# One program block for the blur and the tap stage, with chunk 0 woven into the last blur statistics and four sum buffers for image 1

## What was changed

- The two stages become one program block. Each engine runs its part of stage A and then its part of stage B, without the meeting of all engines between them. Buffers of stage B that share memory with buffers of stage A are guarded by semaphores instead.
- `x1_scale` and `x1_bias` of image 0 are picked during stage A (`pick_image(0)` in step 15), those of image 1 at the end. `affine` is done once for each image: for image 0 ahead of chunk 0, for image 1 after the last chunk's `inverse`.
- On TensorE the last two steps of x1 statistics (two small matmuls each) stand between halves of `forward` and `block_v` of chunk 0. Chunk 0 uses a ring of four PSUM banks, so that the banks of the statistics stay free for them. Chunk 1 is loaded in stage A.
- Image 1 has four buffers for GpSimd's sums instead of two (two more in `xr`). The add of a granule's sum onto DRAM is issued after GpSimd's third addition of the next granule instead of before its first; that of TensorE's sum after the second instead of the first.
- The relu of units 2 and 3 is done in granules 5, 6, 9 and 10 instead of 4, 5, 7 and 8. In the first granule of a unit of image 1, the late tap weights are made ahead of the sums and after the third tap, instead of after the second and the fourth.

```diff
-ACC_RING, SUM_RING, COPY_RING = 2, 2, 4
-OWN_AT, SUM_AT = {3: 3, 4: 3, 5: 1}, {3: 1, 4: 1, 5: 0}
+ACC_RING, SUM_RING, LAST_SUM_RING, COPY_RING = 2, 2, 4, 4
+OWN_AT, SUM_AT = {3: 3, 4: 3, 5: 2}, {3: 1, 4: 1, 5: 3}
-RELU_AT = {1: (1, 0), 2: (1, 1), 4: (2, 0), 5: (2, 1), 7: (3, 0), 8: (3, 1)}
+RELU_AT = {1: (1, 0), 2: (1, 1), 5: (2, 0), 6: (2, 1), 9: (3, 0), 10: (3, 1)}
...
+            @block.tensor
+            def _(pe):
+                mean_over_partitions, var_over_partitions = first.tensor(pe)
+                second.tensor(pe, mean_over_partitions, var_over_partitions)
...
                 load_chunk(sp, x1, xr, chunk_loaded, 0, 0)
+                load_chunk(sp, x1, xr, chunk_loaded, 0, 1)
...
+        for k in range(NS + X1_LAG + 2):
+            slot(k)
+            if k == STEPS + X1_LAG + 3:
+                pick_image(0)
+        pick_image(1)
...
-    WIDE_RING = [RING0, RING0 + 1] + list(range(WV_BANKS))
+    NARROW, NARROW_MM = 4, AT_FIRST["block_t", 0]
+    WIDE_RING = [4, 5, 6, 3, 0, 1, 2]
...
+    def sum_place(g):
+        return g % SUM_RING if g < N_GRAN else (g - N_GRAN + SUM_RING) % LAST_SUM_RING
...
+            else:
+                pe.wait_ge(blur_kept, GPS * (A_STEPS - 1) + n + 1)
+            if n == NARROW_MM:
+                pe.wait_ge(table_done, A_STEPS)
...
-        affine()
-        forward(0, 0)
-        pe.wait_ge(affine_kept, 1)
+        affine(0)
+        mean_over_partitions(A_STEPS + 2)
+        forward(0, 0, (0,))
+        var_over_partitions(A_STEPS + 2)
+        forward(0, 0, (1,))
         pe.wait_ge(weights.wh_built, 1)
         for c in range(CHUNKS):
-            if c < CHUNKS - HELD_V:
+            if c == 0:
+                mean_over_partitions(A_STEPS + 3)
+                block_v(0, c, (0,))
+                var_over_partitions(A_STEPS + 3)
+                block_v(0, c, (1,))
+            elif c < CHUNKS - HELD_V:
                 block_v(0, c)
             block_t(0, c)
...
             inverse(0, c)
+        affine(1)
         block_v(0, CHUNKS - 2)
...
-                        woven = ((D_TAPS[g][1], i, u, LATE[:1]), (D_TAPS[g][3], i, u, LATE[1:]))
+                        tap_weights(i, u, LATE[:1])
+                        woven = ((D_TAPS[g][2], i, u, LATE[1:]),)
...
-            nc.gpsimd.dma_start(out[img, at], sum_p[:, r, :], accum_op=ALU.add).then_inc(sum_stored[r], 16)
+            nc.gpsimd.dma_start(out[img, at], sum_slot(g), accum_op=ALU.add).then_inc(sum_stored[sum_place(g)], 16)
```

More of the change, by code:

```diff
@@ L105 @@
 SETUP = 5
+EARLY_B = KT * BANDS * BR * W + 2 * IRR * CPX + MT * UNITS * BANDS * UPX + CM * (UR + 2) * VP
 def wait_apart(engine, apart, sem, value):
@@ L128, in program, with _, __init__ @@
         with ExitStack() as ctx:
-            stage_a(nc, ctx, sem, ps, x, shifts, mean_a, kern, member_of, x1, x1_scale, x1_bias, weights, sources,
-                    xr, chunk_loaded)
+            first = stage_a(nc, ctx, sem, ps, x, shifts, mean_a, kern, member_of, x1, x1_scale, x1_bias, weights,
+                            sources, xr, chunk_loaded)
         with ExitStack() as ctx:
-            stage_b(nc, ctx, sem, ps, x1, out, x1_scale, x1_bias, weights, xr, chunk_loaded)
+            second = stage_b(nc, ctx, sem, ps, x1, out, x1_scale, x1_bias, weights, xr, chunk_loaded, first)
+            block = ctx.enter_context(nc.Block())
+            @block.sync
+            def _(sp):
+                first.sync(sp)
+                second.sync(sp)
+            @block.tensor
+            def _(pe):
+                mean_over_partitions, var_over_partitions = first.tensor(pe)
+                second.tensor(pe, mean_over_partitions, var_over_partitions)
+            @block.scalar
+            def _(act):
+                first.scalar(act)
+                second.scalar(act)
+            @block.gpsimd
+            def _(pool):
+                first.gpsimd(pool)
+                second.gpsimd(pool)
+            @block.vector
+            def _(dve):
+                first.vector(dve)
+                second.vector(dve)
+class Stage:
+    def __init__(self, sync, tensor, scalar, gpsimd, vector, **shared):
+        self.sync, self.tensor, self.scalar, self.gpsimd, self.vector = sync, tensor, scalar, gpsimd, vector
+        self.shared = shared
 class Weights:
@@ L149, in __init__ @@
         self.bet = sb("bet", [P, MT])
+        self.six = sb("six_t", [P, MT, 2 * UNITS, 6])
+        self.small = sb("small", [P, 19])
+        self.power = sb("power_b", [P, MT])
+        self.xh_affine = sb("xh_affine", [P, 1 + IRR, B])
         self.loaded, self.chain = sem("weights_loaded"), sem("w_chain")
@@ L171, in stage_a @@
     x_in = sb("x_in", [P, X_RING, PAIRS * XP])
+    bands = sb("bands", [P, BAND_RING, GPS, TAPS0, H])
+    band = sb("band", [P, TAPS0, H])
+    shift_m = sb("shift_m", [P, TAPS0, H])
+    w_src = sb("w_src", [P, GR, OQ * 16])
+    w_sign = sb("w_sign", [P, GR, 2, 4])
+    w_term = sb("w_term", [P, 2, 4, OQ * 16])
+    w_sum = sb("w_sum", [P, 2, 4, OQ * 16])
+    w2_mask = sb("w2_mask", [P, TAPS1 * 32])
+    sb("unused", [P, EARLY_B - PAIRS * XP * X_RING - (BAND_RING * GPS + 2) * TAPS0 * H
+                  - GR * (OQ * 16 + 8) - 16 * OQ * 16 - TAPS1 * 32])
     x_out = sb("x_out", [P, OUT_RING, PAIRS * W])
-    shift_m = sb("shift_m", [P, TAPS0, H])
-    band = sb("band", [P, TAPS0, H])
-    bands = sb("bands", [P, BAND_RING, GPS, TAPS0, H])
     kern_b = sb("kern_b", [P, TAPS0, TAPS0])
@@ L183, in stage_a @@
     table_b = sb("table_b", [P, B, STEPS * GPS])
-    pick = sb("pick", [P, B * KT, 2 * CG])
+    pick = sb("pick", [P, KT, 2 * CG])
     six = sb("six", [P, 2 * GPS, 6])
@@ L192, in stage_a @@
     norm_b = sb("norm_b", [P, NORM_RING, GPS])
[L194 to L198, removed]
     const_in = sem("a_const_in")
@@ L220, in stage_a @@
     table_done = sem("table_done")
-    picked = sem("picked")
+    picked, x1_picked = sem("picked"), sem("x1_picked")
     MEAN_BANKS, VAR_BANK = (4, 6), 5
@@ L259, in pipeline, with sync @@
             slot(k)
-    block = ctx.enter_context(nc.Block())
-    @block.sync
-    def _(sp):
+    def sync(sp):
         def load(k):
@@ L298, in _, with scalar @@
                 load_chunk(sp, x1, xr, chunk_loaded, 0, 0)
+                load_chunk(sp, x1, xr, chunk_loaded, 0, 1)
             slot(k, more=k + X_RING < NS)
[L301 to L305, removed]
+    def scalar(act):
         def keep_blur(k, two):
@@ L325, in _, with tensor @@
         pipeline(slot)
-    @block.tensor
-    def _(pe):
+    def tensor(pe):
         def mean_over_partitions(k):
@@ L385, in _, with gpsimd @@
         kernel_sums()
-        pipeline(slot)
-    @block.gpsimd
-    def _(pool):
+        for k in range(NS + BLUR_LAG):
+            slot(k)
+        return mean_over_partitions, var_over_partitions
+    def gpsimd(pool):
         nc.gpsimd.memset(power[:], -0.5).then_inc(setup, 1)
@@ L425, in _, with vector @@
         pipeline(slot)
-    @block.vector
-    def _(dve):
+    def vector(dve):
         CHAIN = 2
@@ L579, in _ @@
         dve.wait_ge(sum_kept, 1)
-        pipeline(slot)
-        dve.wait_ge(table_done, NS)
         n = 0
[L585 to L596, removed]
@@ L599, in stage_b, with pick_image @@
-def stage_b(nc, ctx, sem, ps, x1, out, x1_scale, x1_bias, weights, xr, chunk_loaded):
+        def pick_image(i):
+            nonlocal n
+            of_x1 = rstd[:].rearrange("p b s e -> p (b s) e")[:, X1_LAG + i * STEPS:X1_LAG + (i + 1) * STEPS, GPS:]
+            scales = of_x1.rearrange("p (n t) c -> p n t c", t=2)
+            offsets_x1 = table_b[:, i].rearrange("p (n t c) -> p n t c", t=2, c=CG)
+            chosen = member[:].rearrange("p (n t c) -> p n t c", n=1, t=2).to_broadcast([P, KT, 2, CG])
+            dve.wait_ge(table_done, STEPS * (i + 1))
+            for table, dst in ((scales, x1_scale), (offsets_x1, x1_bias)):
+                nc.vector.tensor_tensor(pick[:].rearrange("p n (t c) -> p n t c", t=2), table, chosen, ALU.mult)\
+                    .then_inc(picked, 1)
+                n += 1
+                dve.wait_ge(picked, n)
+                nc.vector.tensor_reduce(dst[:, i * KT:(i + 1) * KT], pick[:], AX_X, ALU.add).then_inc(picked, 1)
+                n += 1
+                dve.wait_ge(picked, n)
+            dve.sem_inc(x1_picked, 1)
@@ L600, in sb, with stage_b @@
+        for k in range(NS + X1_LAG + 2):
+            slot(k)
+            if k == STEPS + X1_LAG + 3:
+                pick_image(0)
+        pick_image(1)
+    return Stage(sync, tensor, scalar, gpsimd, vector, steps=NS, blur_kept=blur_kept, blurred=blurred,
+                 table_done=table_done, x1_stored=x1_stored, x1_picked=x1_picked)
+def stage_b(nc, ctx, sem, ps, x1, out, x1_scale, x1_bias, weights, xr, chunk_loaded, first_stage):
     def sb(name, shape, dtype=F32):
@@ L612, in stage_b @@
     prod_d = sb("prod_d", [P, D_RING, QM * UPX])
-    xh_affine = sb("xh_affine", [P, 1 + IRR, B])
```

(87 more changed lines are left out.)

## The computation

```python
# x: (16, 512, 64, 64)
def _gn(v, G=32, eps=1e-5):               # group norm, 16 channels a group, no gain
    g = v.reshape(B_, G, C_ // G, H_, W_)
    return ((g - mean(g)) / sqrt(var(g) + eps)).reshape(v.shape)

x = x + conv_ref(_gn(x), kernel)          # layer 0: one 4x4 blur kernel for every channel

# layer 1: y = _gn(x), 64 groups of 8 turned copies (D4 symmetry)
t  = relu(group_norm(d4_1x1(y, w1), gamma, beta, cmid))       # 256 channels
w  = einsum('oi,bighw->boghw', w2, t.reshape(b, cmid, 8, h, w)) + b2
wv = nine taps for each pixel, turned by the group's element
xv = d4_1x1(y, w_v)                                           # 512 channels
out = (wv * unfold_patches(xv, 3)).sum(over the nine taps)
x = x + out
```

## Baseline

| | before |
|---|---|
| time, median of 3 runs | 687.38 us (685.18 to 724.86) |
| the profiled execution's own time | 683.25 us |
| its span, slowest core | 681.3 us (cores 674.4 to 681.3) |
| granted TensorE clock, mean of the cores | 0.964 to 0.974 |
| TensorE matmul busy | 593.2 us (87%) |
| VectorE busy | 476.9 us (70%) |
| GpSimd busy | 440.9 us (65%) |
| ScalarE busy | 334.4 us (49%) |

### Its profile

The page is one execution under the profiler, slowest core; times in us unless marked ns, Lnnn a source line. Parts: engine busy times, 40 slices in busy tenths (PEclk is TensorE's granted clock), DMA queues, the critical chain, the costliest instruction groups (busy, mean ns, idle before and its releaser), DMA issues.

```text
span 681.3 us, 14426 instructions; the slowest of 8 cores (674.4 to 681.3 us)
## 1 busy us (share of the span) xinstructions
PE 593.2 (87%) x5824; PEld 216.6 (32%) x5824; DVE 476.9 (70%) x785; ACT 334.4 (49%) x570; POOL 440.9 (65%) x307
## 2 busy tenths in 40 slices
PE   0699999995999997999999999998887987979864
PEld 0233333333332222333423423432321333323311
DVE  3689999753011020958778697888798989799993
ACT  0133322331677775676576667667525334444331
POOL 0667778855000000597889889986877978778783
PEclk9999999996999997999999999999989888989988
DMA  8989998875424640099887878665678878778877
GB/s 247 337 203 256 257 255 204 185 156 137 116 71 125 144 135 1 5 183 179 167 144 133 184 132 167 113 111 106 122 116 160 142 146 144 143 122 154 134 130 101
DMA packets 115201, 103.28 MB, mean 152 GB/s; under 512 B 71360, under 2 KB 104640, under 8 KB 113088
## 3 DMA queue, kind: packets, MB, share of 16 engines
q1 hardware_dynamic: 106064, 69.34, 39.6%
q0 software_dynamic: 9072, 33.03, 32.8%
HBM read 52.55 MB, written 66.58 MB: 175 GB/s over the span
## 4 chain that ended last, share of the span: by engine, by line
PE 42%; ACT 10%; DMA 8%; POOL 8%; issue 4%; DVE 1%; POOLq 0%; ACTq 0%; DVEq 0%
PE ps L993 14%; PE ps L935 9%; DMA out<-acc 8%; POOL sum_p L1368 7%; PE ps L976 7%; PE ps L925 6%; PE ps L962 3%; PE ps L950 3%; ACT acc L1215 3%; ACT t L1229 2%; ACT acc L1212 2%; ACT val L1203 1%; ACT val L1196 1%; DMA out<-sum_p 1%; ACT xh L1119 1%
## 5 line engine op out<-in xcount | busy, mean ns | idle before, releaser
L1368 POOL TENSOR_TENSOR sum_p<-sum_p,prod_p 128x1024 f32<-128x1024 f32 x115 | 293.3, 2550 | 35.8 <-DVE prod_p L1400 25.7
L1400 DVE TENSOR_TENSOR prod_p<-ps,val 128x1024 f32<-128x1024 f32 x115 | 135.6, 1215 | 37.1 <-POOL sum_p L1368 31.7
L1400 DVE TENSOR_TENSOR prod_d<-ps,val 128x1024 f32<-128x1024 f32 x102 | 118.1, 1213 | 19.3 <-ACT ps L1224 18.6
L993 PE MATMUL ps<-prod_d,base 64*64 64x512 f32 x816 | 104.3, 627 | 19.4 <-ACT val L1203 9.2
L355 PE MATMUL ps<-x_in,bands 64*64 64x512 f32 x1024 | 119.9, 605 | 0.0
L935 PE MATMUL ps<-xh,wh 128*32 128x512 f32 x768 | 89.1, 595 | 4.4 <-ACT t L1140 1.2
L317 ACT ACTIVATE x_out<-ps,norm_b 128x512 f32<-128x512 f32 x64 | 40.5, 684 | 81.8 <-PE ps L355 81.8
L1387 DVE BATCH_NORM_STATS2 six_t<-t 128x6 f32<-128x512 f32 x32 | 19.7, 679 | 80.4 <-ACT t L1140 80.4
L962 PE MATMUL ps<-xm,base 128*32 128x256 f32 (+1 forms) x1024 | 71.2, 415 | 4.8 <-ACT xm L1182 1.8
L976 PE MATMUL ps<-t,w 128*32 128x256 f32 x1152 | 70.2, 392 | 2.5 <-ACT t L1229 2.5
L1212 ACT ACTIVATE acc<-ps 128x512 f32<-128x512 f32 x32 | 19.1, 598 | 95.9 <-PE ps L993 95.9
(11 more groups left out here) (77 smaller groups left out, 632.5 us busy)
## 6 DMA issues: line engine op xcount, KB each, us to landing
x_in<-x SPq DMA_DIRECT2D x16, 1072.0 KB, 8.9
x<-x_out SPq DMA_DIRECT2D x32, 512.0 KB, 6.4
xr<-x SPq DMA_DIRECT2D x64, 256.0 KB, 5.1
out<-x SPq DMA_DIRECT2D x128, 128.0 KB, 5.0
out<-acc POOLq DMA_DIRECT2D x32, 512.0 KB, 6.5
out<-sum_p POOLq DMA_DIRECT2D x31, 512.0 KB, 5.9
w_src<-wsrc SPq DMA_DIRECT2D x1, 384.0 KB, 24.6
w<-w2t SPq DMA_DIRECT2D x1, 288.0 KB, 24.2
```

The costliest lines, as they stand in the source:

```text
L993: mm = nc.tensor.matmul(ps[H2 * side:H2 * side + H2, sums[a], :], same[rows, rows], d_slot(g, tap)[rows, a * HALF:(a + 1) * HALF], start=( ...
L1368: nc.gpsimd.tensor_tensor(total, total, prod_p[:, k % P_RING, :], ALU.add).then_inc(p_added, 1)
L1400: return nc.vector.tensor_tensor(dst.rearrange("p (m r w) -> p m r w", m=count, w=W), taps_of(tap).rearrange("p (m r w) -> p m r w", m=1, ...
```

## Measured

Faster: a run takes 2.9% less time than it did.

The kernel after takes 666.0 us (median of 4 runs, 664.64 to 666.93), beside 686.28 us for the kernel before: a ratio of 0.971, 95% interval 0.968 to 0.975. One of the four runs before, 724.86 us, fell in a slower state of the chip; the ratio leaves it out, and the median of the other three is 685.18 us. The profiled execution took 666.93 us; the spans of its cores are 656.0 to 664.8 us.

A forecast was written before the change was run, and what follows sets the result against it. A serial chain was taken to bound the kernel between the stages, TensorE the later chunks, VectorE to be closest to a limit in image 1: 687.4 less 8 less 6 is about 673 us, between 667 and 682.

The forecast's parts named there:

- the start of the sum: Time of the kernel before, from which the forecast savings were taken off: 687.4 us.
- The chain between the stages: Last blur to first block matmul: 17.5 us bound by a serial chain; statistics beside forward work save about 9 us.
- the remainder: Between the stages after the change: affine, forward, small statistics matmuls and last conversion, some 8.5 us.
- The affine matmuls: Between the stages: about 1.5 us that must still come ahead of the first block matmul.
- The forward matmuls: Chunk 0, between the stages: 5 us still in the chain, cut by the small statistics matmuls.
- The small statistics matmuls: Between the stages, cutting the forward work of chunk 0: put at 1 us together.
- The last conversion: Between the stages, counted ahead of the first block matmul: about 1 us.
- What is given back: About 0.5 us of statistics chunk 0's block matmuls don't hide, about 1 us for the second affine; 8 us should hold.
- Image 1: VectorE closest to a limit, with 13.8 us of named waits; under half counted as gain: 6 us.
- its first reason: Image 1: four buffers remove VectorE's 6.1 us of waits for the sum buffer.
- GpSimd's wait: Image 1: later store takes most of 17.3 us, and VectorE's 2.8 us wait for GpSimd; own waiting mostly slack, not counted.
- The way to the other side: Image 1: later sum stores delay residual copies about 1.5 us in 14 granules, 21 us back, so 694 us; slower 0.03.

The follow-up runs named there:

- the larger fillers: The kernel before with 22 added matmuls of the blur's shape, whose result nobody reads, in TensorE's gaps after the last blur: 685.6 us, ratio 1.001.

## Afterwards

### Why the direction was right and the size was not

The prediction said 673 us (667 to 682); the kernel took 666.0. The main cause of the outcome is that the last blur statistics no longer stand ahead of chunk 0 but beside it: from the last blur matmul to the first block matmul it took 18.7 us before and 6.7 after, and with the four small statistics matmuls alone put back ahead of chunk 0 it took 15.3 us, and the kernel 674.7 us, 8.7 more (timed in other rounds).

The forecast was 7 us too high. Of these, 3.6 us lie between the stages, where the change was forecast to bring 8 us and brought 11.6. Some 2 us lie in the start of the sum: 687.4 us was the median of three runs, one of them at 724.86, and the middle of the three others that are now on record is 685.2. Of the rest no run shows a cause.

**The chain between the stages: right in kind, mis-sized in the remainder.** The prediction named it as bound by a serial chain and foresaw that the statistics would run beside the forward work. It put what stays after the change at 8.5 us, counted from the end of ScalarE's last blur activation, and so the gain at 9 us. Measured from that same point it was 5.4 us (154.94 to 160.30), and the gain 12 us. Term by term:

- The affine matmuls were put at 1.5 us, after ScalarE's end. They took 1.13 us (153.85 to 154.98), nearly all of it before ScalarE's end at 154.94, since the program lets them start when the first bank of the last blur step is converted. The whole term was free.
- The forward matmuls were put at 5 us, after the 5.08 us in the chain before. They took 3.84 (two times 1.92).
- The small statistics matmuls were put at 1 us together. They delayed the forward work by 0.5 (0.28 us ahead of it and 0.25 between its halves).
- The last conversion was put at about 1 us and took it (0.99, from 159.31 to 160.30).

**The step that failed is the size of this remainder: 8.5 us forecast, 5.4 measured.** 1.5 of the 3.1 us are the affine matmuls, counted in the chain though they overlap ScalarE's end. 1.2 are the forward matmuls, whose price was read off a stretch at half clock. Before, TensorE had been busy 0.63 and then 0.95 of 4 us after the last blur, and its granted clock had gone from 1.00 to 0.50, that is from 2.4 to 1.2 GHz, on all eight cores, for 10 to 14 us; the 32 forward matmuls took 5.3 to 6.6 us in it. After the change the clock stays at 1.00 across the boundary. The Trainium skill, "TensorE: Matmul & The Clock Gate", section "Part 1: The HAM clock gate (the "warmup" mystery)", says that the array's clock is at half when TensorE idles and that activity releases it; the trace agrees, with 0.50 after the stretch of little work and 1.00 where the forward matmuls fill it.

That the clock made the forward matmuls slow was shown in the kernel before, with 22 matmuls whose result nobody reads added to the gaps between the last blur and the affine matmuls: the 32 forward matmuls then took 3.72 us on every core, and from the first affine to the first block matmul it took 5.6 us instead of 8.6. So the change also gave back 3.0 us of clock, of which the statistics matmuls in between take up 0.8 (6.45 us after, beside 5.61). A gain in the kernel's time from the clock alone was not shown. The 22 added matmuls delayed the statistics (685.6 us beside 683.8 without them); 8 of them left the clock at half during the forward work on six cores (683.9 us beside 683.7).

**What is given back: over-priced.** From the 9 us the prediction took off 0.5 for statistics not hidden and nearly 1 for the second affine. Chunk 0 became 0.4 us longer, as said of the statistics. The second affine cost no more than 0.3: the time from chunk 0's first `inverse` matmul to VectorE's last statistic of `t` is 70.05 us in both kernels, and the stretch behind it became 0.3 longer. The net at granule 0 is 11.6 us (270.56 to 258.98), not 8. It then held through image 0, as said: 222.4 us before, 222.6 after.

**Image 1: right in size, wrong in its first reason.** 6 us were predicted, as under half of 13.8 us of VectorE's waits, and 6.2 measured (176.3 to 170.1 us over its products); that the two agree so closely is in part luck. The prediction let the four buffers remove the first part, VectorE's 6.1 us of waits for a free sum buffer. With four buffers and the early places of the additions onto DRAM image 1 took 175.4 us, with two buffers and the early places 175.2: the buffers alone bring nothing, and the wait turns into one for GpSimd (5.8 us for a buffer and 1.4 for GpSimd with two, 6.0 for GpSimd with four). What brings the gain is the later issue of the additions, with the four buffers there: GpSimd no longer stops until TensorE's sum has landed (17.3 us before, 3.4 after). The prediction called GpSimd's wait mostly slack and counted for it no more than VectorE's 2.8 us of waiting for GpSimd, of which only 0.3 lie behind image 1's first product; yet with the early places put back image 1 took 5.3 us more. The moved relus and tap weights bring 2.8 us beside the new sums, and 1.1 beside the old ones.

**The way to the other side did not come.** The later stores were to delay the residual copies by up to 1.5 us a granule. GpSimd, which must wait for a copy before it adds onto it, shows no such wait in image 1 after the change, and the end after the last product is 10.0 us in both kernels.

What stays open: how the 3.4 us that the change keeps between the stages, even with the statistics matmuls put back ahead of chunk 0, part among the meeting of the engines, the last norm and the picks; whether the later additions need the four buffers, and which of the two moved places counts; and the 1.3 us between the 17.9 us that the traces lost and the 19.2 us of the times (685.18 to 666.0), which lie within the interval of the ratio (17.3 to 22.2 us).

### What to carry to other kernels

Where a serial chain of small steps stands between two stages, put the next stage's first independent work between its steps. Price that work from rows at full granted clock (look at the clock of the very stretch from which a duration is read), and ask of each term whether its inputs are ready before the chain's start, so that it costs nothing. A wait for a free buffer is no sign that buffers are short; look at what the engine that should free it waits for itself. Here issuing two DMAs one and three additions later, with four buffers, brought 5 us where two more buffers alone brought none. And cut a window of waits at the stage's own events: a window that began 19 us early showed a wait of 6.6 us of which 1.1 belonged to the stage.

### What was not expected of the hardware

- Between the last blur and the affine matmuls TensorE did only four small statistics matmuls, and its granted clock went from 1.00 to 0.50 on every core. On the slowest core it stayed there until 171 us, more than 6 us into the work of the next stage, which ran at full load by then.
- Twelve matmuls of 64x64 on 512 columns of float32 on two of the array's four tiles took 5.37 us, 0.45 us each, in the kernel with the larger fillers. The blur's 16 on all four tiles took 3.67 us, 0.23 us each. A filler priced by the blur's matmuls was priced at half.
